# Graph-convolution stages: scores as 128 more columns of a projection, with another order of calls

### What is the reference?

```python
u = einsum('bid,bjd->bij', h, h) / sqrt(D)
delta = softmax(u, axis=-1) * adjacency
attn = delta / (sum(delta, axis=-1, keepdims=True) + 1e-10)
hl, hs, hr = h @ wl.T + b_l, h @ ws.T + b_s, h @ wr.T + b_r
ctx = (attn * upper) @ hl + diag(attn)[..., None] * hs + (attn * lower) @ hr
o = (ctx - mean) / sqrt(var + LN_EPS) * g + beta
h = relu(o)
```

### What does the change do?

The rounded input is kept beside the rounded weights, in one tile: for the four slots in `JOINT` a row of a weight is `[h of graph 0 | 384 columns of the weight | h of graph 1]`. The first projection of each graph multiplies by 512 adjoining columns, 128 of which are the input, and so yields scores (now from the split parts) and values in one PSUM bank. The separate score product, its bank and, in the first sub-layer, the copy `h_f` are gone. The order of jobs is left, right, self or right, left, self, graph by graph; the attention product is last in a visit; calls are reordered on every engine. The first and third stages address the input in the new tile.

```diff
+        wide = ctx.enter_context(nc.sbuf_tensor("w_wide_" + part, [P, len(self.JOINT), KC, KC + GB, S], F32R))
...
+        return w, joint, wide[:, :, :, 0:2 + KC:1 + KC]
...
+    elif late_own:
+        late, early = late_own, len(his)
+        products = products[0:2 * early:2] + with_rlos + products[1:2 * early:2]
...
@@ digcn_phase, tensor engine
-            def scores(v):
-                pe.wait_ge(f_ready, v + 1)
-                after(pe, e_ready, GB * v)
-                for b in range(GB):
-                    for c in range(KC):
-                        i = pe.matmul(us[:, 0, b], h_f[:, c, b], h_f[:, c, b], start=(c == 0), stop=(c == KC - 1))
-                i.then_inc(us_ready, 1)
...
             def project(j, it, l, p, v):
+                b, s = j % GB, side(j, p)
                 if j == 0:
-                    pe.wait_ge(h_ready, v + 1)
+                    pe.wait_ge(hh_ready, v + 1)
                 if j in (1, 2):
                     after(pe, self_taken, GB * (v - 1) + j)
                 else:
                     after(pe, lo_taken, LO_JOBS * v + (j - RING + 1 if j else 0))
+                if j in (3, 4):
+                    pe.wait_ge(e_ready, GB * v + j - 2)
...
+                if j < GB:
+                    split_product(
+                        pe, pj[:, j],
+                        [h_of(joint_hi, l, p, b)[:, c] for c in range(KC)], [h_of(joint_lo, l, p, b)[:, c] for c in range(KC)],
+                        [joint_hi[w][:, c, b:b + 1 + KC].rearrange("p g s -> p (g s)") for c in range(KC)],
+                        [joint_lo[w][:, c, b:b + 1 + KC].rearrange("p g s -> p (g s)") for c in range(KC)],
+                        late_own=(h_ready, v + 1) if j == 0 else None).then_inc(pj_ready, 1)
...
-                scores(v)
                 project(0, it, l, p, v)
+                project(1, it, l, p, v)
+                project(2, it, l, p, v)
                 if l:
                     transpose_exps(it, l, p, v)
-                project(1, it, l, p, v)
-                project(2, it, l, p, v)
                 project(3, it, l, p, v)
+                project(4, it, l, p, v)
                 if has_next:
                     open_visit(ni, nl, np_, v + 1)
-                project(4, it, l, p, v)
+                project(5, it, l, p, v)
                 attend(v)
-                project(5, it, l, p, v)
@@ digcn_phase, vector engine, half
+                if has_prev:
+                    row_sums(v - 1)
+                    close_sums(v - 1)
+                    add_bias(0, pl, v - 1)
+                if has_prev:
+                    add_bias(1, pl, v - 1)
+                if has_prev:
+                    add_own(v - 1)
                 if l:
-                    row_max(it, l, p, v)
-                if has_prev:
-                    add_own(v - 1)
+                    row_max(0, it, l, p, v)
+                if has_prev:
                     close_stats(v - 1)
+                if l:
+                    row_max(1, it, l, p, v)
+                take_lo(0, p, v)
+                if has_prev:
                     close_variance(v - 1)
-                take_lo(0, v)
+                if done:
+                    residual(it - 1, k, v)
+                take_lo(1, p, v)
...
                 if has_prev:
                     shift(v - 1)
+                take_lo(2, p, v)
                 diagonal(it, p, v)
+                open_sums(p, v)
...
                 take_attention(v)
-                if first(v):
-                    tail.output(dve, tail_pairs[0])
-                take_lo(2, v)
-                take_lo(3, v)
+                take_lo(3, p, v)
...
-                if has_prev and pl == L - 1:
-                    residual(pi, pp)
@@ digcn_phase, gpsimd
             def scale_rows(it, p, v):
                 g = 2 * it + p
                 pool.wait_ge(tn_ready, v + 1)
                 after(pool, t3_ready, g)
+                pool.wait_ge(a_ready, v + 2)
```

More of the change, by code:

```diff
@@ L77, in __init__, with slots @@
         self.phase = 0
+    def slots(self, nc, ctx, part):
+        wide = ctx.enter_context(nc.sbuf_tensor("w_wide_" + part, [P, len(self.JOINT), KC, KC + GB, S], F32R))
+        rest = ctx.enter_context(nc.sbuf_tensor("w_" + part, [P, self.SLOTS - len(self.JOINT), KC, H], F32R))
+        joint = {slot: wide[:, i] for i, slot in enumerate(self.JOINT)}
+        others = [slot for slot in range(self.SLOTS) if slot not in joint]
+        w = {slot: rest[:, i] for i, slot in enumerate(others)}
+        for slot in joint:
+            w[slot] = joint[slot][:, :, 1:1 + KC].rearrange("p c g s -> p c (g s)")
+        return w, joint, wide[:, :, :, 0:2 + KC:1 + KC]
     def enter(self):
@@ L205, with __init__ @@
 class Constants:
-    def __init__(self, nc, ctx, name, rows_in, cols_in=()):
+    def __init__(self, nc, ctx, name, rows_in, cols_in=(), over=None, rows=0):
         self.sources = [a.partition_broadcast(P) for a in rows_in], list(cols_in)
-        self.row = ctx.enter_context(nc.sbuf_tensor(name + "_row", [P, len(rows_in), H], F32))
+        self.row = over.row if over else ctx.enter_context(nc.sbuf_tensor(name + "_row", [P, max(rows, len(rows_in)), H], F32))
         self.col = ctx.enter_context(nc.sbuf_tensor(name + "_col", [P, max(1, len(cols_in)), KC], F32))
@@ L275, in rows, with split_product @@
     return w.rearrange("(c p) n -> p c n", p=P)
-def split_product(pe, out, his, los, rhis, rlos, first=True, close=True, late=None, late_lo=None):
+def split_product(pe, out, his, los, rhis, rlos, first=True, close=True, late=None, late_lo=None, late_own=None):
     products, with_rlos = [], []
@@ L323, in gat_phase @@
         h_f = m.sb("h_f", [KC, GB, S])
[L324 to L327, removed]
+        h_hi = [shared.beside_hi[:, p] for p in range(2)]
+        h_lo = [shared.beside_lo[:, p] for p in range(2)]
+        g_hi, g_lo = (beside[:, 2:4].rearrange("p w c b s -> p c w b s") for beside in (shared.beside_hi, shared.beside_lo))
         v_hi = m.sb("v_hi", [GB, HE], F32R)
@@ L771, in project @@
                     for s in range(2):
-                        out = bank[:, s * GB * S:(s + 1) * GB * S]
+                        out = bank[:, s * GB * S:(s + 1) * GB * S].rearrange("p (b s) -> p b s", b=GB)
                         w = 3 * l + s
                         i = split_product(
[L775 to L778, removed]
+                            pe, out, [w_hi[w][:, c, j * P:(j + 1) * P] for c in range(KC)],
+                            [w_lo[w][:, c, j * P:(j + 1) * P] for c in range(KC)],
+                            [h_hi[p][:, c] for c in range(KC)],
+                            [h_lo[p][:, c] for c in range(KC)],
                             late=(h_ready, v + 1) if j == 0 and s == 0 else None)
@@ L783, in project @@
                         pe, bank[:, 0:H], [h_hi[p][:, c, b] for c in range(KC)], [h_lo[p][:, c, b] for c in range(KC)],
-                        [w_hi[:, w, c] for c in range(KC)], [w_lo[:, w, c] for c in range(KC)])
+                        [w_hi[w][:, c] for c in range(KC)], [w_lo[w][:, c] for c in range(KC)])
                 i.then_inc(pj_ready, 1)
@@ L941, in digcn_phase, with h_of, side, values @@
         block = ctx.enter_context(nc.Block())
+        def h_of(joint, l, p, b):
+            return joint[w_slots[3 * l + p]][:, :, (1 + KC) * b]
+        def side(j, p):
+            return (p, 1 - p, 2)[j // GB]
+        def values(j):
+            at = S if j == 0 else 0
+            return pj[:, j % RING, at:at + H]
+        def score(b):
+            return pj[:, b, H * b:H * b + S]
         def prev_of(it, k):
@@ L997, in open_visit @@
                     pool.wait_ge(adj_loaded[p], base + 16 * it + 16)
-                    after(pool, au_ready, v - 1)
+                    after(pool, au_ready, GB * (v - 1))
                     pool.sem_inc(pool_gate, 1)
@@ L1018, in attention @@
                 for b in range(GB):
-                    i = pool.tensor_tensor(au[:, b], (e_t if l else e_s)[:, b].unsqueeze(1).broadcast_to([P, 2, S]),
-                                           masks[p][:, b, 0:2], ALU.mult)
-                i.then_inc(au_ready, 1)
+                    if not l:
+                        pool.wait_ge(e_ready, GB * v + b + 1)
+                    pool.tensor_tensor(au[:, b], (e_t if l else e_s)[:, b].unsqueeze(1).broadcast_to([P, 2, S]),
+                                       masks[p][:, b, 0:2], ALU.mult).then_inc(au_ready, 1)
             def scale_rows(it, p, v):
@@ L1063, in half @@
                 if has_prev and pl == L - 1:
-                    shift_rows(pi, pp)
+                    scale_rows(pi, pp, v - 1)
+                add_own(v)
                 if has_next:
                     open_visit(ni, nl, np_, v + 1)
-                add_own(v)
+                if has_prev and pl == L - 1:
+                    shift_rows(pi, pp)
+                if first(v) and tail.kind != "mha":
+                    tail.out_norm(pool, 1)
```

(129 more changed lines are left out.)

102 lines of the change are left out of this document (49 added, 53 removed).

### What did one profiled run look like?

One profiled execution on the slowest core, in us unless ns is written; L12 is line 12 of the kernel. 1 busy time (PEld: TensorE's weight loads), 2 busy tenths in 40 slices (PEclk: granted clock), 3 DMA queues, 4 the chain that ended last, 5 costly groups with the idle time before them and its releaser, 6 DMA issues. The chain is left out here.

```text
span 2937.0 us, 67539 instructions
## 1 busy us (share of the span) xinstructions
PE 2855.7 (97%) x21632; PEld 2754.0 (94%) x21632; DVE 2404.7 (82%) x5899; ACT 1924.0 (66%) x4968; POOL 1470.8 (50%) x1446
## 2 busy tenths in 40 slices
PE   8999999999998999999999997999999998999997
PEld 7999999999998999999999997898898997999997
DVE  5887887887887887888788788788888886899998
ACT  4444444444445667667667665888888887777776
POOL 1323323323323554554554553556656555777776
PEclk9999999999999999999999998999999999999998
DMA  5111011011012011011011011111111111222221
GB/s 174 37 43 43 29 43 43 29 43 43 29 44 70 28 38 36 25 39 36 25 39 36 25 38 31 58 50 43 44 50 38 50 50 38 66 62 70 67 62 58
DMA packets 124413, 137.39 MB, mean 47 GB/s; under 512 B 8128, under 2 KB 124352, under 8 KB 124352
## 3 DMA queue, kind: packets, MB, share of 16 engines
q1 hardware_dynamic: 124352, 136.62, 15.2%
HBM read 82.06 MB, written 54.53 MB: 47 GB/s over the span
## 5 line engine op out<-in xcount | busy, mean ns | idle before, releaser
L294 PE MATMUL g_pj<-w_hi,g_h_hi 128*128 128x384 f32 x2112 | 730.0, 346 | 5.2 <-DVE g_h_lo L1249 3.1
L294 PE MATMUL g_pj<-w_hi,g_h_lo 128*128 128x384 f32 x2112 | 712.3, 337 | 0.0
L294 PE MATMUL g_pj<-w_lo,g_h_hi 128*128 128x384 f32 x2112 | 483.5, 337 | 0.0
L294 PEld LDWEIGHTS g_pj<-w_hi,g_h_hi 128*128 128x128 f32 x2112 | 399.0, 189 | 9.2 <-DVE g_h_lo L1249 3.4
L294 PEld LDWEIGHTS g_pj<-w_hi,g_h_lo 128*128 128x128 f32 x2112 | 399.4, 189 | 0.0
L294 PEld LDWEIGHTS g_pj<-w_lo,g_h_hi 128*128 128x128 f32 x2112 | 378.5, 188 | 0.0
L1043 POOL TENSOR_TENSOR g_own<-g_vself,g_bself 128x384 f32<-128x384 f32 x192 | 192.9, 1013 | 217.8 <-ACT g_bself L1121 156.9
L1735 ACT ACTIVATE mh_e_s<-mh_a_s,mh_nb 128x128 f32<-128x128 f32 x768 | 297.0, 394 | 1.6 <-DVE mh_nb L1829 1.6
L294 PE MATMUL g_pj<-g_h_hi,w_hi 128*128 128x256 f32 x1152 | 289.3, 281 | 1.8 <-ACT g_h_hi L528 1.8
L294 PE MATMUL g_pj<-g_h_hi,w_lo 128*128 128x256 f32 x1152 | 288.9, 280 | 0.0
L1115 ACT ACTIVATE g_v_hi<-g_pj 128x384 fp32r<-128x384 f32 x384 | 184.3, 484 | 110.9 <-PE g_pj L294 109.7
(11 more groups left out here) (207 smaller groups left out, 8185.2 us busy)
## 6 DMA issues: line engine op xcount, KB each, us to landing
x<-o SPq DMA_DIRECT2D x96, 384.0 KB, 2.8
xin<-x SPq DMA_DIRECT2D x96, 384.0 KB, 3.6
xin<-in_x SPq DMA_DIRECT2D x32, 384.0 KB, 3.6
out_x<-o SPq DMA_DIRECT2D x32, 384.0 KB, 2.8
adjin<-in_adj SPq DMA_DIRECT2D x64, 128.0 KB, 3.3
adjin<-adj_t SPq DMA_DIRECT2D x64, 128.0 KB, 3.3
adj_t<-g_adj_t SPq DMA_DIRECT2D x32, 128.0 KB, 2.9
raw<-in_L_gnn_W_left SPq DMA_DIRECT2D x3, 576.0 KB, 4.7
```

What stands on the lines that cost most here:

```text
L294: last = pe.matmul(out, a, b, start=(first and i == 0), stop=(close and i == len(products) - 1))
```

### How fast was the old version?

| What | Value |
| --- | --- |
| median of three runs | 2940.28 us |
| the profiled execution, its own time | 2938.71 us |
| its span in the profile | 2937.0 us |
| TensorE matmul (PE) busy | 2855.7 us, 97% |
| TensorE weight load (PEld) busy | 2754.0 us, 94% |
| VectorE (DVE) busy | 2404.7 us, 82% |
| ScalarE (ACT) busy | 1924.0 us, 66% |
| GpSimd (POOL) busy | 1470.8 us, 50% |
| one visit of the fourth stage, 2592.48 to 2606.12 us | 13.64 us: PE 13.64, DVE 12.76, ACT 10.25, POOL 10.55 |
| granted TensorE clock, whole span | 0.99 |

### What was predicted before the run?

TensorE was taken to bound the kernel where the change acts, VectorE nearly as full. Savings of 29 us and up to 9 us, together 38, less 25 us of returning waits, gave 13 us: 2928 us, range 2896 to 2962 us.

### What happened to the run time?

Run time went up by 0.87%.

The kernel after takes 2965.8 us (median of four runs, 2965.49 to 2968.18) against 2940.05 us before: ratio 1.0087, 95% interval 1.007 to 1.0104. It is slower by 26 us.

A forecast was written before the change was run, and what follows sets the result against it.

The forecast's parts named there:

- strongest way to a slower kernel: VectorE's chain, lengthened by GpSimd's residual work, holds the fifth projection 0.7 us in 64 visits, exponentials 0.5 in 32: 2963 us.
- TensorE's own saving: Separate score product (1.34 us) replaced by 128 more columns in 18 matmuls (1.04 us): 0.30 us a visit, 29 us over 64 + 32.
- The waits that were to return: TensorE waiting for VectorE's closing of a visit: 0.3 us in 64 visits with a residual, 0.2 in 32 others, 25 us.
- one stretch of VectorE's work: VectorE's work before the ring's second bank is free, bias passes to residual sum: some 7.5 us in order.
- the wait at the fifth: TensorE reaches the fifth projection near 7.2 us, VectorE frees the bank after some 7.5: 0.3 us in 64 visits, 19 us.
- The 9 us of waits for the exponentials: Second sub-layer: transposes waited 9.4 us for ScalarE; two more projections ahead of them may remove up to 9 us.
- the 38 us that the forecast counted before waits: 29 us from dropping the separate score product plus up to 9 us of waits for the exponentials.

### Why was the prediction wrong?

The forecast was 2928 us, 12 us faster, with a range of 2896 to 2962 us; 2965.8 us were measured, 26 us slower. The forecast also named a strongest way to a slower kernel, 2963 us by longer waits for VectorE. That such waits took the gain is right; that its number comes within 3 us is partly luck, since 10.8 us of the 26 come from the third stage, which is not in it.

**TensorE's own saving was right.** Scores as 128 more columns in 18 matmuls were put at 1.04 us against 1.34 us for the old score product, 0.30 us a visit. In a visit after, the two products of 512 columns take 4.11 us (2589.46 to 2593.57 us); two of 384 columns and the score product took 2 x 1.56 + 1.34 = 4.46 us, so 0.35 us are saved. With one bias pass left out of the new kernel, so that VectorE has less to do, a visit of the fourth stage takes 13.16 us, where the old kernel's took 13.60 to 13.64 us.

**The waits that were to return were mis-sized: this is the step that failed.** The forecast gave back 25 us (0.3 us in 64 visits, 0.2 us in 32). Taking 1.2 us of VectorE's work from the loop in each visit, and nothing from TensorE, freed 52 us, twice the term. That is the main cause of the missing gain: after an attention product VectorE closes the visit (bias passes, own term, statistics, values' rests, residual) and, with GpSimd and ScalarE, makes the next attention's rest, which the next attention product needs. In the fourth stage this loop is as long as the visit: VectorE begins to close at 2589.66 us and ends the attention's rest at 2600.62 us, 10.96 us later; TensorE starts the product 0.26 us after that, and VectorE begins to close the next visit 2.39 us after the start, together 13.61 us. With one bias pass left out, the rest is done 1.41 us before TensorE comes to the product, and TensorE's own work sets the 13.16 us. The same cut was not tried in the old kernel; its visit of 13.64 us holds 13.48 us of matmuls one after another (1.34 + 6 x 1.56 + 0.65 + 2.13), which leaves 0.16 us for it to free. VectorE had little room already before: it was busy for 12.76 of 13.64 us, and is for 12.99 of 13.61 us after. When TensorE's part of the visit shrank, the loop did not; a visit of the fourth stage stayed at 13.61 us, and an iteration of four visits of the second stage went from 55.19 to 55.66 us. The forecast added up one stretch of VectorE's work against TensorE's next four projections and looked for the wait at the fifth; it should have closed the loop over a whole visit, attention product included. In the fourth stage's visit the fifth projection takes only 0.11 us more than with one bias pass left out; the fourth (0.08 us), the sixth (0.18 us) and the attention product (0.08 us) lose time too.

**The 9 us of waits for the exponentials did not go.** Two more projections ahead of the transposes were to cover them. The wait rose from 9.4 to 14.2 us: the row maxima, which the exponentials need, stand in the same VectorE chain, which now begins later. With one bias pass left out of that chain the wait is gone. The second and fourth stages then take 1370.7 us, 37.6 us less than the old kernel's 1408.3 us, close to the 38 us that the forecast counted before waits, though 6.1 us of a wait at the second stage's end are still in them.

**Moving work along the loop gained nothing.** With the attention product put back ahead of the sixth projection the new kernel took 2986.3 us, with 41.7 us of TensorE waiting for the attention's rest. With the residual sum moved behind the third value rest it took 2968.8 us, although GpSimd's power then fell from 1.46 to 0.70 us. In the old kernel, with the old order of calls, moving the attention product to the end alone cost 148 us (3089.1 us). The new kernel does not pay that; which of its edits avoids it was not tried apart.

**The third stage was not in the sum at all, and cost 10.8 us.** The forecast took the addressing of the input in the new tile as free. Its inputs now begin at an odd multiple of 64 bytes in a partition, where they had begun at a multiple of 128. In the old kernel, moving these inputs by 64 bytes and nothing else made it 2950.7 us, 9.8 us slower; laying the two graphs four blocks apart from the old start changed nothing (2941.3 us). Nine matmuls of 256 columns take 1.08 us instead of 1.02 us; 32 visits with 54 of them make 1728 x 0.0067 = 11.5 us.

**The end of the second stage was not in the sum.** Its 14 middle iterations take 5.8 us longer (965.11 to 1738.35 before, 968.22 to 1747.30 after), its beginning 2.1 us and its end 4.6 us. The beginning's 2.1 us are gone with one bias pass left out, so they belong to the loop. At the end TensorE stands for 6.2 us before one attention product, because VectorE forms a next weight's rest ahead of the attention's rest there, and ScalarE rounds that weight late in the visit: VectorE stands idle for 6.84 us until ScalarE has rounded it.

```profile
1795.37 1.36 DVE L114 TENSOR_TENSOR w_wide_lo<-raw,w_wide_hi 128x1152 fp32r<-128x1152 f32 x1 [6.84 <-ACT w_wide_hi L108]
...
1797.59 0.66 PE L309 MATMUL g_cx<-g_v_hi,g_a_hi 128*128 128x388 f32 x1 [6.16 <-DVE g_a_lo L1289]
```

TensorE's granted clock, 1.00 before this stop, is 0.50 (the 1.2 GHz level) when it goes on, until about 1803.4 us: the matmuls of 388 columns follow each other in 0.32 us instead of 0.18. In the run with the attention product put back, in which that weight's rest was also formed behind the attention's rest, the longest such wait was 1.1 us. That the order of the weight's calls is the whole of the 4.6 us was not tried alone.

By stages: 1.0 + 12.6 + 10.8 + 2.3 = 26.7 us between the profiled spans. The start of the inputs accounts for the 10.8, as a run of its own shows; in the 14.9 of the second and fourth stages TensorE's saving has been taken back by the loop, as the run with one bias pass shows, and the second stage's end comes on top. With the measured sizes the forecast's own sum closes: 38 us saved, 52 back in place of 25, and 10.8 in the third stage make 25 us slower.

### What carries over to other kernels?

Before work is taken from a bound engine, add up the loop that runs from its product over the other engines to the product that waits for their result; if it is as long as the visit, shorten it first: the two reorderings tried in the new kernel gained nothing, and 1.2 us less in the loop gained 52 us. When a tile is laid out anew, look at every stage that reads it, and where its data begin in a partition, not at the stage of the change alone.

### What did the runs show of the hardware?

- Where the moving operand starts sets the pace of matmuls of 256 columns: from a multiple of 128 bytes nine took 1.02 us, from an odd multiple of 64 they took 1.08 us, in the kernel after and in the old kernel with its inputs moved by 64 bytes. The loads of the weights between them went from 188 to 191 ns, though in that run the weights had not moved. The starts are those that the program allots.
- A slower pace does not lengthen every stage. In the first stage of the kernel before, where the input starts at an odd multiple of 32, nine took 1.05 us; after, from an odd multiple of 64, they took 1.08 us. For the 3456 such matmuls of its projections that would be 11.5 us, an estimate from these two figures, yet the stage got only 1.0 us longer; why is open, and the start at an odd multiple of 32 was not tried alone.
- A small operation of GpSimd is held by VectorE's large one: the power over 128 x 2 took 0.70 us (median) in the kernel before and with VectorE's residual sum moved away, and 1.46 us beside that sum. The Trainium skill, "SBUF — State Buffer", section "SBUF: two separate sides", says that VectorE and GpSimd share a pair of ports, and that an operation of VectorE with two inputs in SBUF and one of GpSimd that reads SBUF lock each other out of it: the one that starts first has the pair for its whole instruction. The trace agrees: the power began at 2595.27 us, just after the residual sum (2595.24 to 2596.20), and ended at 2596.76.
